# Turning Q and K by DMA in their natural layout, with the scores one unit later, in a fused cross-attention and ternary feed-forward kernel

## The chip, the cores and the metric

The kernel runs on one core of one Trainium2 chip. The metric is the device time of the whole program in microseconds (us). Three runs of the kernel before took 794.29, 794.48 and 796.94 us; their median is 794.48 us.

## What is computed

The reference takes x of 16 x 64 x 512 (1024 rows, called latents) and a context of the same shape. It does one layer of two parts:

```
kv    = concat(context, layernorm(x))                  # 128 rows for each of 16 batches
q     = rms_norm(layernorm(x) @ Wq) * q_norm_w         # 32 heads of 128
k     = rms_norm(kv @ Wk) * k_norm_w                   # 8 key/value heads of 128
v     = kv @ Wv
probs = softmax(q . k / sqrt(128))                     # over 128 keys
x     = x + (probs @ v) @ Wo
h     = layernorm(x), rounded to 8 bit per row
x     = x + quant(silu(h @ tern(w_gate)) * (h @ tern(w_up))) @ tern(w_down)    # 512 -> 1376 -> 512
```

`tern` rounds a weight matrix to -1, 0 or 1 by the mean of its absolute values. The attention keeps float32 accuracy: each operand of a product is split into a high part and a low part, and the product is three matmuls (high by high, high by low, low by high).

## The kernel before, in words

**Units.** The work of the attention is cut into 64 units (`UNITS`): 8 rounds, one for each key/value head with its 4 query heads, times 8 tiles of two batches (128 latent rows and twice 128 key rows). Unit `n` is tile `j = n % 8` of round `n // 8`. Every engine has its own program with a function `step(n, ...)`; the first and the last round are written out, and the six rounds between them are a hardware loop. Order within an engine is the order in the code, and semaphores hold the engines together.

**TensorE (PE), L1094 to L1148.** Within `step(n)`: the K and V product of unit n into bank `b_kv` (two groups of 12 matmuls, one for each batch); between the two groups `transpose_q(n-1)`, four float32 transposes of `qn` into bank `b_qt`; then `pv(n-2)` (6 matmuls), `scores(n-1)` (12 matmuls in float16), the Q product of unit n into `b_q` (12 matmuls of 512 columns); then two float32 transposes of `kn` into `b_kt`; then `out_product(n-2)` (12 matmuls of 512 columns into `b_o`) and `transpose_p(n-1)` (four transposes of the probabilities into `b_pt`). In the first round the latents are transposed as well (`transpose_lat`).

**ScalarE (ACT), L459 to L494.** It writes the high parts: `high_pt`, `split_w` (a piece of the next round's weights), `high_qt` (float16, with a reordering of the heads), the squares of K, `v_hi`, `high_ot`, the exponentials `exps(n-1)`, the squares of Q, and `kt_hi` (float16, scaled by the normalisation weights `wk`, a value per partition). In the middle rounds it also sums the absolute values of a feed-forward weight piece.

**VectorE (DVE), L723 to L760.** It writes the low parts and the rest: `low_pt`, `low_qt`, `row_max`, `norm_k` (`kn`), `low_ot`, `low_v`, `normalise`, `split_w`, the product of Q by its inverse length (`qn`, L753), `kt_lo` (L757), `add_out`. `q_norm_w` and `k_norm_w` are multiplied into one weight, which is applied to K after its transposition.

**GpSimd (POOL), L351 to L363** computes the inverse lengths: a sum and a power for K (`k_power`) and for Q (`q_power`), on 2 and 4 values per partition.

**SyncE (SP), L250 to L303** issues all DMAs from one queue: in each unit of the middle rounds one load of 320 KB for the next round's weights (L262), which waits until an older piece has been split, and one of 176 KB for the sums (L297). From unit 57 on, ternary weights are loaded, scaled by ACT and clipped by DVE (`tern`, 24 turns of 352 KB).

**The drain and the feed-forward.** After unit 63 the last products of the attention are interleaved with the feed-forward of tile 0 (L1241 to L1261). The gate and up products of a chunk go to `b_kv` and `b_qt`, or to `b_q` and `b_s`. Eight feed-forward tiles follow, each on all engines.

## Time and profile before

| What | us |
|---|---|
| Median of three runs | 794.48 |
| Span of the profiled execution, from its first to its last instruction | 793.4 |
| PE busy in this span | 776.6 (98%) |
| DVE busy | 536.2 (68%) |
| ACT busy | 534.6 (67%) |
| POOL busy | 175.3 (22%) |

The page of the profiled execution gives its span and no further time of it; the median of the runs lies 1.1 us above this span. The granted TensorE clock is 1.000 of full speed over the span. Matmuls are pipelined, so the profile shows one that starts before the one ahead has ended; the distance from start to start is what a matmul costs in a row of matmuls. A busy share of 98% on PE therefore tells that it is hardly ever empty, not how fast it is.

### The profile page before, as it was taken

How to read it: one execution, taken by the hardware profiler on the slowest of the kernel's cores; microseconds unless marked ns; L12 is line 12 of the kernel's file. 1: busy time of each engine (PE TensorE's matmuls, PEld its weight loads, DVE VectorE, ACT ScalarE, POOL GpSimd, SP SyncE). 2: the span in 40 equal slices, each digit the busy share in tenths (PEclk: the TensorE clock that was granted, in tenths of full speed). 3: DMA queues.
4: the chain of work that ended last, by engine and by line, in shares of the span. 5: the costliest groups of instructions: out<-in, count | busy, mean ns of one | idle time of the engine just before them, and what ended most of it. 6: DMA issues, size and time to landing. Idle time of an engine off the chain costs nothing.

```text
span 793.4 us, 15799 instructions
## 1 busy us (share of the span) xinstructions
PE 776.6 (98%) x5400; PEld 675.3 (85%) x5400; DVE 536.2 (68%) x1089; ACT 534.6 (67%) x1891; POOL 175.3 (22%) x314
## 2 busy tenths in 40 slices
PE   7899999999999999999999999999999999999997
PEld 6798899988899888999888998889998889986663
DVE  6887666566666665665666666656666578888995
ACT  5766666666666666666666666666666587877885
POOL 2332212222212222122222222221222212211110
PEclk9999999999999999999999999999999999999999
DMA  6231021111011110111111111101110223220001
GB/s 248 71 117 34 28 68 52 52 43 59 28 51 51 51 51 29 48 42 60 51 39 37 51 51 51 51 17 60 51 51 26 74 92 105 82 89 1 28 26 54
DMA packets 23216, 45.12 MB, mean 57 GB/s; under 512 B 2576, under 2 KB 8848, under 8 KB 23184
## 3 DMA queue, kind: packets, MB, share of 16 engines
q1 hardware_dynamic: 23184, 44.71, 17.4%
q8 instruction: 18, 0.29, 0.2%
q14 instruction: 14, 0.11, 0.0%
HBM read 42.60 MB, written 2.10 MB: 56 GB/s over the span
## 4 chain that ended last, share of the span: by engine, by line
PE 92%; DVE 4%; ACT 2%; POOL 1%; DMA 1%; issue 1%; SPq 0%; DVEq 0%; ACTq 0%; POOLq 0%
PE b_q L1041 8%; PE b_o L1043 7%; PE b_kv L1041 7%; PE b_kv L1043 7%; PE b_q L1043 7%; PE b_kv L1042 7%; PE b_o L1041 7%; PE b_o L1042 7%; PE b_q L1042 7%; PE b_pt L1083 3%; PE b_qt L1091 3%; PE b_ot L1041 2%; PE b_ot L1042 2%; PE b_s L1041 2%; PE b_ot L1043 2%; PE b_o L1216 2%
## 5 line engine op out<-in xcount | busy, mean ns | idle before, releaser
L1041 PE MATMUL b_kv<-w_parts,kvt_hi 128*128 (+1 forms) x512 | 154.8, 302 | 1.2 <-DVE kvt_lo L669 1.2
L1043 PE MATMUL b_kv<-w_parts,kvt_lo 128*128 (+1 forms) x512 | 144.5, 282 | 0.0
L455 ACT ACTIVATE prob<-b_s,s_neg,wstat 128x128 f32<-128x128 f32 x256 | 114.0, 455 | 45.2 <-DVE s_neg L688 44.9
L1042 PE MATMUL b_kv<-w_parts,kvt_hi 128*128 (+1 forms) x512 | 144.3, 282 | 0.0
L1041 PE MATMUL b_o<-w_parts,ot_hi 128*128 (+1 forms) x256 | 105.4, 412 | 0.2 <-DVE ot_lo L705 0.2
L1041 PE MATMUL b_q<-w_parts,kvt_hi 128*128 (+1 forms) x256 | 105.3, 411 | 0.2 <-DVE w_parts L641 0.2
L1043 PE MATMUL b_o<-w_parts,ot_lo 128*128 (+1 forms) x256 | 100.9, 394 | 0.0
L1043 PE MATMUL b_q<-w_parts,kvt_lo 128*128 (+1 forms) x256 | 100.6, 393 | 0.0
L1042 PE MATMUL b_q<-w_parts,kvt_hi 128*128 (+1 forms) x256 | 100.2, 391 | 0.0
L1042 PE MATMUL b_o<-w_parts,ot_hi 128*128 (+1 forms) x256 | 100.2, 391 | 0.0
L429 ACT ACTIVATE pt_hi<-b_pt 128x512 fp32r<-128x512 f32 x64 | 38.3, 599 | 90.0 <-PE b_pt L1083 90.0
L1041 PEld LDWEIGHTS b_kv<-w_parts,kvt_hi 128*128 128x128 f32 x512 | 97.5, 190 | 1.4 <-issue 1.4
L1042 PEld LDWEIGHTS b_kv<-w_parts,kvt_hi 128*128 128x128 f32 x512 | 97.8, 191 | 0.0
L686 DVE TENSOR_REDUCE s_max<-b_s 128x4 f32<-128x512 f32 x64 | 44.2, 691 | 79.0 <-PE b_s L1043 77.9
L1043 PEld LDWEIGHTS b_kv<-w_parts,kvt_lo 128*128 128x128 f32 x512 | 97.3, 190 | 0.0
L753 DVE TENSOR_TENSOR qn<-b_q,q_r 128x512 f32<-128x512 f32 x64 | 44.3, 692 | 72.5 <-POOL q_r L363 72.5
L361 POOL TENSOR_TENSOR q_v<-q_ss,rms_eps 128x4 f32<-128x4 f32 x64 | 31.4, 491 | 239.6 <-ACT sq_junk L487 239.6
L355 POOL TENSOR_TENSOR k_v<-k_ss,rms_eps 128x2 f32<-128x2 f32 x64 | 14.0, 218 | 277.8 <-ACT sq_junk L434 277.8
L679 DVE TENSOR_TENSOR qt_lo<-b_qt,qt_hi 128x512 f16<-128x512 f32 x64 | 44.3, 692 | 40.8 <-ACT qt_hi L444 40.6
L487 ACT ACTIVATE sq_junk<-b_q 128x128 f32<-128x128 f32 x256 | 67.4, 278 | 2.2 <-PE b_q L1043 2.2
L363 POOL TENSOR_TENSOR q_r<-q_v,half 128x4 f32<-128x4 f32 x64 | 65.9, 1029 | 5.0
L434 ACT ACTIVATE sq_junk<-b_kv 128x128 f32<-128x128 f32 x128 | 34.3, 274 | 45.7 <-PE b_kv L1043 45.7
(148 smaller groups left out, 1964.5 us busy)
## 6 DMA issues: line engine op xcount, KB each, us to landing
raw<-w_attn SPq DMA_DIRECT2D x56, 320.0 KB, 2.9
raw<-w_ffn SPq DMA_DIRECT2D x48, 176.0 KB, 2.7
raw<-w_ffn SPq DMA_DIRECT2D x24, 352.0 KB, 3.5
w_raw<-w_attn SPq DMA_DIRECT2D x8, 320.0 KB, 6.9
acc<-x SPq DMA_DIRECT2D x8, 256.0 KB, 3.6
raw<-ctx_t SPq DMA_DIRECT2D x8, 256.0 KB, 3.7
y<-res SPq DMA_DIRECT2D x8, 256.0 KB, 2.0
norm_row<-norm_w SPq DMA_DIRECT2D x1, 128.0 KB, 5.0
```

What stands on the lines that cost most here:

```text
L361: pool.tensor_tensor(q_v[:, :], q_ss[:, :], rms_eps[:, :], ALU.add).then_inc(q_sum_done, 1)
L363: pool.tensor_tensor(q_r[:, :], q_v[:, :], half[:, :], ALU.pow).then_inc(q_r_done, 1)
L429: act.activation(pt_hi[:, :], b_pt[:, :], ACT.Copy).then_inc(pt_hi_done, 1)
L434: i = act.activation(sq_junk[:, b, :], b_kv[:, 2 * b * HD:(2 * b + 1) * HD], ACT.Square, scale=1.0 / LIFT, accum_out=k_ss[:, b:b + 1])
L455: e = act.activation(prob[:, i, :], b_s[:, i * P:(i + 1) * P], ACT.Exp, bias=s_neg[:, i:i + 1], scale=s_scale, accum_out=p_sum[:, i:i + 1])
L487: i = act.activation(sq_junk[:, 2 + h, :], b_q[:, h * HD:(h + 1) * HD], ACT.Square, scale=1.0 / LIFT, accum_out=q_ss[:, h:h + 1])
L679: dve.tensor_tensor(qt_lo[:, :].rearrange("p (b h t) -> p h b t", b=2, h=HPG), b_qt[:, :].rearrange("p (h b t) -> p h b t", b=2, h=HPG), q ...
L686: dve.tensor_reduce(s_max[:, :], b_s[:, :].rearrange("p (i k) -> p i k", i=4), AX.X, ALU.max).then_inc(max_done, 1)
L753: dve.tensor_tensor(qn[:, :, :], b_q[:, :].rearrange("p (h d) -> p h d", h=HPG), q_r[:, :].rearrange("p (h o) -> p h o", o=1).to_broadcast ...
L1041: pe.matmul(dst, hi, rhi, start=first, stop=False)
L1042: pe.matmul(dst, hi, rlo, start=False, stop=False)
L1043: return pe.matmul(dst, lo, rhi, start=False, stop=last)
```

## The change

- `kn` and `qn` are no longer transposed by PE. The low and high float16 parts are made in natural layout, in `ks` (128 rows x 512) and `qs` (128 rows x 1024): DVE writes the high part with a cast copy (`norm_k`, `norm_q`), POOL the low part with a subtraction (`low_k`, `low_q`).
- SP turns them with `dma_start_transpose`: `turn_k` in one DMA of 128 KB into `kt` (two buffers), `turn_q` in two DMAs of 128 KB, one for each batch, into `qt` (one buffer). `turn_q(n)` waits for the scores of unit n-1, since these read `qt`.
- The normalisation weight is now a row (`wrow`) and is applied by DVE in natural layout, in two instructions per unit (`kn`).
- `scores` moves from unit n-1 to n-2 within `step(n)`, and with it `row_max`, `exps`, `normalise` and `transpose_p`; `pv`, `out_product`, `high_pt`, `low_pt`, `high_ot`, `low_ot` and `add_out` move from n-2 to n-3. `v_hi` and `v_lo` get four buffers instead of two. `norm_q(n-1)` runs at the start of DVE's `step(n)`, not at the end of `step(n-1)`.
- The loop of SP is written out. The loads of a unit are issued one unit ahead, between `turn_q(n-1)` and `turn_k(n)`, and so are the ternary loads of the last round.
- The second products of the feed-forward (up) get two banks of their own (`b_up`), which the removal of `b_kt` and `b_qt` leaves free; `b_s` serves for the transposes of `xq`.
- In the drain one more unit of scores, probabilities and output is done after unit 63, in another order with the feed-forward chunks of tile 0.

The core of the diff:

```
 PE, step(n)
-                    if b == 0 and (not peeled or n >= 1):
-                        transpose_q(n - 1)
                 i.then_inc(kv_mm, 1)
+                if not peeled or n >= 3:
+                    pv(n - 3, j - 3)
                 if not peeled or n >= 2:
-                    pv(n - 2, j)
-                if not peeled or n >= 1:
-                    scores(n - 1)
+                    scores(n - 2, j - 2)
...
-                pe.wait_ge(kn_done, n + 1)
-                for b in range(2):
-                    i = pe.transpose(b_kt[:, b * P:(b + 1) * P], kn[:, b, :], ident[:, :])
-                i.then_inc(kt_mm, 1)
...
+                if not peeled or n >= 3:
+                    out_product(n - 3, n0 if j >= 3 else n0 - TILES)
                 if not peeled or n >= 2:
-                    out_product(n - 2, n0 if j >= 2 else n0 - TILES)
-                if not peeled or n >= 1:
-                    transpose_p(n - 1)
+                    transpose_p(n - 2)

 PE, scores
-                pe.wait_ge(qt_lo_done, n + 1)
-                pe.wait_ge(kt_lo_done, n + 1)
+                pe.wait_ge(qt_in, n * 32 + 32)
+                pe.wait_ge(kt_in[j % 2], landed(n, j, 16))
+                need(pe, exp_done, n)

 SP
+            def turn_q(n):
+                sp.wait_ge(qs_lo_done, n + 1)
+                need(sp, s_mm, n)
+                for b in range(2):
+                    sp.dma_start_transpose(qt[:, b, :, :],
+                                           qs[b * NQ:(b + 1) * NQ, :, :].rearrange("p a c -> p (a c)")).then_inc(qt_in, 16)
+            def turn_k(n, j):
+                sp.wait_ge(ks_lo_done, n + 1)
+                need(sp, s_mm, n - 1)
+                sp.dma_start_transpose(kt[:, j % 2, :, :], ks[:, :, :].rearrange("p a c -> p (a c)")).then_inc(kt_in[j % 2], 16)
...
+            def load_for(n):
+                j = n % TILES
+                load_w(n - j + TILES, j)
+                need(sp, abs_done, n - TILES - 1)
+                sp.dma_start(raw[:, 2 + j % 2, 0:ABS_CH],
+                             w_ffn[:, (n - TILES) * ABS_CH:(n - TILES + 1) * ABS_CH]).then_inc(abs_in[j % 2], 16)
+            load_for(TILES)
+            for n in range(TILES, UNITS - TILES):
+                turn_q(n - 1)
+                if n + 1 < UNITS - TILES:
+                    load_for(n + 1)
+                turn_k(n, n)

 POOL
+            def low_k(n):
+                pool.wait_ge(ks_hi_done, n + 1)
+                pool.tensor_tensor(ks[:, 1, :], kn[:, :, :].rearrange("p b d -> p (b d)"), ks[:, 0, :],
+                                   ALU.subtract).then_inc(ks_lo_done, 1)
+            def low_q(n):
+                pool.wait_ge(qs_hi_done, n + 1)
+                pool.tensor_tensor(qs[:, 1, :], qn[:, :, :].rearrange("p h d -> p (h d)"), qs[:, 0, :],
+                                   ALU.subtract).then_inc(qs_lo_done, 1)
...
                 for j in range(TILES):
+                    low_q(n0 + (j - 1))
                     k_power(n0 + j)
+                    low_k(n0 + j)
                     q_power(n0 + j)

 DVE
+            def norm_q(n):
+                dve.wait_ge(q_r_done, n + 1)
+                need(dve, qs_lo_done, n)
+                dve.tensor_tensor(qn[:, :, :], b_q[:, :].rearrange("p (h d) -> p h d", h=HPG),
+                                  q_r[:, :].rearrange("p (h o) -> p h o", o=1).to_broadcast([P, HPG, HD]),
+                                  ALU.mult).then_inc(qn_done, 1)
+                dve.wait_ge(qn_done, n + 1)
+                if not (isinstance(n, int) and n < 1):
+                    dve.wait_ge(qt_in, n * 32)
+                dve.tensor_copy(qs[:, 0, :], qn[:, :, :].rearrange("p h d -> p (h d)")).then_inc(qs_hi_done, 1)
...
-                if not peeled or n >= 1:
-                    low_qt(n - 1)
+                    norm_q(n - 1)
...
+                for b in range(2):
+                    dve.scalar_tensor_tensor(out=kn[:, b, :], in0=b_kv[:, 2 * b * HD:(2 * b + 1) * HD],
+                                             scalar=k_r[:, b:b + 1], in1=wrow[:, :],
+                                             op0=ALU.mult, op1=ALU.mult).then_inc(kn_done, 1)
+                dve.wait_ge(kn_done, n * 2 + 2)
+                dve.tensor_copy(ks[:, 0, :], kn[:, :, :].rearrange("p b d -> p (b d)")).then_inc(ks_hi_done, 1)

 ACT, step(n)
-                if not peeled or n >= 1:
-                    high_qt(n - 1)
...
-                act.wait_ge(kt_mm, n + 1)
-                act.activation(kt_hi[:, :], b_kt[:, 0:2 * P], ACT.Copy, scale=wk).then_inc(kt_hi_done, 1)
```

## Rows read from the trace of the kernel before

**Rows 1.** The page: busy time of each engine, and the chain that ended last by engine.

```profile
PE 776.6 (98%) x5400; PEld 675.3 (85%) x5400; DVE 536.2 (68%) x1089; ACT 534.6 (67%) x1891; POOL 175.3 (22%) x314
...
PE 92%; DVE 4%; ACT 2%; POOL 1%; DMA 1%; issue 1%; SPq 0%; DVEq 0%; ACTq 0%; POOLq 0%
```

**Rows 2.** Busy us (and instructions) of each engine in five windows, then clock, DMA share, GB/s.

```profile
31.26:42.60 11.34, 9.99 (x67) 8.58 (x67) 10.00 (x22) 7.11 (x27) 4.11 (x7) 1.00 0.06 14
...
42.60:53.94 11.34, 11.34 (x82) 10.18 (x81) 9.67 (x20) 7.77 (x28) 3.22 (x9) 1.00 0.45 149
...
300.00:400.00 100.00, 100.00 (x697) 89.46 (x695) 62.71 (x121) 64.96 (x255) 22.76 (x37) 1.00 0.14 46
...
688.50:699.40 10.90, 10.90 (x77) 9.79 (x76) 9.07 (x23) 8.59 (x28) 2.27 (x4) 1.00 0.32 100
...
710.40:721.00 10.60, 9.66 (x72) 7.25 (x71) 9.26 (x21) 8.62 (x19) 1.03 (x4) 1.00 0.00 0
```

**Rows 3.** Timeline of PE in one unit: start, us, line, operation, output<-inputs.

```profile
302.72 0.39 PE L1043 MATMUL b_q<-w_parts,kvt_lo 128*128 x1
...
302.95 0.38 PE L1137 MATMUL b_kt<-ident,kn 128*128 128x128 f32 x2
...
303.09 0.48 PE L1041 MATMUL b_o<-w_parts,ot_hi 128*128 x1
...
303.40 0.39 PE L1042 MATMUL b_o<-w_parts,ot_hi 128*128 x1
...
306.28 0.36 PE L1041 MATMUL b_kv<-w_parts,kvt_hi 128*128 x1
...
310.39 0.23 PE L1041 MATMUL b_s<-kt_hi,qt_hi 128*128 128x128 f16 x1
...
311.04 0.48 PE L1041 MATMUL b_q<-w_parts,kvt_hi 128*128 x1
```

**Rows 4.** The chain that ended last, in order of time: start, us, what.

```profile
98.48 0.44 PE b_pt L1083 x4
...
100.34 0.44 PE b_qt L1091 x4
...
109.41 0.44 PE b_pt L1083 x4
```

**Rows 5.** Groups of DVE: form xcount | busy us, mean ns | idle before.

```profile
L679 DVE TENSOR_TENSOR qt_lo<-b_qt,qt_hi 128x512 f16<-128x512 f32 x64 | 44.3, 692 | 40.8 <-ACT qt_hi L444 40.6
...
L757 DVE SCALAR_TENSOR_TENSOR kt_lo<-b_kt,wstat,kt_hi 128x256 f16<-128x256 f32 x64 | 30.4, 476 | 0.0
...
L694 DVE TENSOR_TENSOR kn<-b_kv,k_r 128x256 f32<-128x256 f32 x64 | 27.1, 423 | 1.4 <-issue 0.9
...
L885 DVE TENSOR_SCALAR xq<-xn 128x512 bf16<-128x512 f32 x8 | 3.3, 414 | 0.0
```

**Rows 6.** Groups of ACT, same columns.

```profile
L444 ACT ACTIVATE qt_hi<-b_qt 128x512 f16<-128x512 f32 x64 | 38.1, 596 | 37.6 <-PE b_qt L1091 37.6
...
L493 ACT ACTIVATE kt_hi<-b_kt,wstat 128x256 f16<-128x256 f32 x64 | 31.5, 492 | 0.0
```

**Rows 7.** Groups of POOL: its power for K, its one wide operation.

```profile
L357 POOL TENSOR_TENSOR k_r<-k_v,half 128x2 f32<-128x2 f32 x64 | 45.2, 706 | 5.0
...
L327 POOL TENSOR_SCALAR_AFFINE_SELECT ident<-ident 128x128 f32<-128x128 f32 x1 | 0.3, 292 | 0.2 <-POOL ident L324 0.2
```

**Rows 8.** DMA issues: form xcount, KB each, median us from issue to landing.

```profile
raw<-w_attn SPq DMA_DIRECT2D x56, 320.0 KB, 2.9
...
y<-res SPq DMA_DIRECT2D x8, 256.0 KB, 2.0
...
norm_row<-norm_w SPq DMA_DIRECT2D x1, 128.0 KB, 5.0
```

**Rows 9.** Timeline of PE in the first units, idle time before in brackets.

```profile
22.04 0.66 PE L1091 MATMUL b_qt<-ident,qn 128*128 128x128 f32 x4 [1.25 <-DVE qn L753]
...
42.79 0.36 PE L1041 MATMUL b_kv<-w_parts,kvt_hi 128*128 128x256 f32 x1
```

More of the change, by code:

```diff
@@ L171, in bank @@
             return es.enter_context(nc.psum_tensor(name, [P, 512], F32))
-        b_kv, b_q, b_kt, b_qt, b_s, b_pt, b_ot, b_o = (
-            bank(f"b_{x}") for x in ("kv", "q", "kt", "qt", "s", "pt", "ot", "o"))
+        b_kv, b_q, b_s, b_pt, b_ot, b_o = (bank(f"b_{x}") for x in ("kv", "q", "s", "pt", "ot", "o"))
+        b_up = es.enter_context(nc.psum_tensor("b_up", [P, 2, 512], F32))
+        b_lat = b_up[:, 0, :]
+        b_fsum = b_up[:, 1, 0:3]
+        b_xqt = b_s[:, 0:HID // 2].bitcast(BF16)
         def sems(names):
@@ L216, in need, with landed @@
                 eng.wait_ge(s, count)
+        def landed(n, j, each):
+            return (n - j % 2) * (each // 2) + each
         def w_cols(n0, lo, c0, width):
@@ new lines, in _, with load_tern @@
+            load_for(TILES)
[4 more added lines that the diff above has]
+                turn_k(n, n)
+            def load_tern(turns):
+                for t in turns:
+                    if t < 4:
+                        sp.wait_ge(w_lo_done, UNITS)
+                        sp.wait_ge(abs_done, ABS_N)
+                    else:
+                        sp.wait_ge(t_clipped, t - 3)
+                    sp.dma_start(raw[:, t % 4, :], w_ffn[:, t * TCH:(t + 1) * TCH]).then_inc(tern_in[t % 4], 16)
@@ L308, in store @@
+            load_tern(range(4))
+            for n in range(UNITS - TILES, UNITS):
+                turn_q(n - 1)
+                if n >= T_FIRST:
+                    load_tern(range(max(4, 3 * (n - T_FIRST) + 3), 3 * (n - T_FIRST) + 6))
+                turn_k(n, n)
+            turn_q(UNITS - 1)
+            load_tern(range(3 * (UNITS - T_FIRST) + 3, TURNS))
             def store(t0, j):
@@ L371, in _ @@
                 if n >= 1:
+                    low_q(n - 1)
                     k_power(n)
+                low_k(n)
                 q_power(n)
@@ L382, in _ @@
                 k_power(n)
+                low_k(n)
                 q_power(n)
+            low_q(UNITS - 1)
             with pool.Fori(1, TILES // 2) as pair:
@@ L1179, in gate_up @@
                     pe.wait_ge(h_done, 4 * t + (c - 1))
-                for w, b in ((0, (b_kv, b_q)[c % 2]), (1, (b_qt, b_s)[c % 2])):
+                for w, b in ((0, (b_kv, b_q)[c % 2]), (1, b_up[:, c % 2, :])):
                     for k in range(KC):
```

294 lines of the change are left out of this document (136 added, 158 removed).

## Prediction, before the changed kernel was run

> **What bounds the kernel now.** The page comes first. It gives PE as busy for 98% of the span and as 92% of the chain that ended last; DVE, the next in the chain, has 4% [rows 1]. The windows then tell whether that is one picture or an average. In the middle rounds PE is never idle in 100 us, while DVE works 62.7 us, ACT 65.0 and POOL 22.8; in the last round DVE is at 9.07 of 10.90 us; at the start (31.26 to 42.60) DVE is at 10.00 of 11.34 us and PE at 9.99, and in the drain DVE is at 9.26 of 10.60 us [rows 2]. So the 61 units from unit 3 on are bound by PE, and the ends about equally by DVE. The timeline of PE tells what a unit consists of [rows 3], and the chain gives its length: the transposes of the probabilities start at 98.48 and 109.41, a period of 10.93 us [rows 4]. 64 of these are 700 us of 793.4, and what shortens PE's list in a unit shortens the kernel as long as everyone else keeps the pace.
>
> **The PE part.** The four transposes of Q take 0.44 us of the chain each unit [rows 4]; that includes the slower first matmul behind them. Those of K: the last Q matmul starts at 302.72 and the transposes at 302.95, so such a matmul costs 0.23. The first output matmul starts at 303.09 and the second at 303.40 [rows 3]. Without the transposes they would start at 302.95 and 303.18, so 0.22 us go. Together 0.66 us, and a new period of 10.93 - 0.66 = 10.27 us. Over 64 units: **-42.2 us**. Nothing is added on PE.
>
> **What must keep a pace of 10.27 us.** I lay out the new unit with time 0 at the start of the K/V product (306.28 in the old unit). Scores ended at 311.04 - 306.28 = 4.76; without the Q transposes they run from about 3.65 to 4.3 [rows 3]. Q then ends at 7.2, the output product at 9.95, the probabilities' transposes at 10.27.
>
> *DVE.* `qt_lo` (0.69) and `kt_lo` (0.48) go; `kn` (0.42) becomes two instructions of half the width [rows 5]. The trace has no such cast copies. The nearest row is the one-input operation from float32 to 2 byte with 512 columns, 0.41 us [rows 5]; as bounds for the copy of Q I take 0.3 and 0.69 (the two-input width), value 0.41, and for K's half the width 0.28. Two half-width `kn` lie between 0.42 and 2 x 0.42; I take 0.56. Change: -0.69 - 0.48 - 0.42 + 0.41 + 0.28 + 0.56 = -0.34 us with busy time 6.85 of 10.93 before [rows 2]. The bounds give -0.6 to +0.4. In order (0.7 for 512 columns, 0.4 for 256, as in [rows 5]): low P 0.9 to 1.6, `norm_q` to 2.7, row maximum 4.4 to 5.4, low O to 6.1 (PE wants it at 7.2), `norm_k` and its copy to 7.0, low V to 7.4, normalise to 8.4 (PE wants it at 9.95), weight split to 9.2, `add_out` after the output product. Each deadline keeps 1 us or more. In the last round up to three ternary turns and the row statistics come on top (9.07 of 10.90 now [rows 2]); 9.07 less 0.34 in 10.27 is 85%, with less slack in order.
>
> *ACT* loses 0.60 and 0.49 us [rows 6] and gains nothing: 7.1 becomes 6.0 per unit.
>
> *POOL* gets two wide subtractions. Its one wide row has one input: 128 columns in 0.29 us [rows 7]. From it 512 columns are 1.2 us, 256 are 0.6; below, DVE's 0.69 for this width; above, twice my value for the second input, 2.4 and 1.2. What waits: `low_q` stands ahead of `k_power`, which `norm_k` needs. `low_q` starts at 2.75 with 1.2 ends at 3.95, the sum and the power (0.71 [rows 7], with the sum 0.9) at 4.9; DVE asks for it at 6.1. With 2.4 it is there at 6.1, still in time. Cost 0; without this cover each further us on POOL is a us on `norm_k`, of which 1.5 are absorbed ahead of the probabilities' transposes.
>
> *SP and the DMAs.* Per unit three turns of 128 KB are added in the one queue. `turn_q(n)` can be issued when `scores(n-1)` have ended (4.3, they read the one `qt`) and must have landed when `scores(n)` start at 3.65 + 10.27 = 13.9: a window of **9.6 us** for both, two loads behind them. DVE's cast copy of the next Q asks for the landing at 12.6 already, but has 1.7 us of idle time before the next row maximum. `turn_k` is issued at about 7.7, behind `low_k`, and is wanted 16 us later. The loads ahead of it wait for the split of a piece two units back, which has happened, so SP is not held by them; they take 2.9 us to land and have six. The trace shows no turning DMA. Nearest rows: 256 KB out of SBUF in 2.0 us, and 128 KB in short rows in 5.0 us, beside other loads [rows 8]. Bounds per turn 2.0 and 5.0; in a row two are 2.5 to 10.0. I take 3 each and 5 for the pair, since both ends of a turn lie in SBUF as one end of the 2.0 row does, but its rows are short. That is half the window: hidden, cost 0. At the upper bound it is not (rival 2).
>
> The Trainium skill speaks on both sides here. "Advanced Engine Details and Errata", section "X-Bar Transpose (TRN2)", holds that such DMAs are about as fast as plain ones; by it the sum stays. "VectorE: DVE Perf Modes", section "The three transpose paths", gives 1309 ns for a 128 x 128 square by DMA against 390 on TensorE; that is the side of rival 2. No row here decides between them.
>
> **The ends.** With everything a unit later, PE lacks one unit of pv, scores, output product and probabilities at the start (6 matmuls at half of 0.23, scores 0.65, 12 x 0.23, transposes 0.44 [rows 3, 4]: 4.6 us) and has it in the drain. At the start that work would have been cheap to lose: PE waits 1.25 us for `qn` in unit 1 [rows 9], and unit 3 starts only at 42.79 [rows 9]. By DVE's list (it loses row maximum, normalise, low P, low O, `add_out`: 3.8 us) I get unit 3 at about 37 instead of the 40.8 that three shorter units give: 3.5 us gained. The drain gets 4.6 us of PE work and 3.8 + 0.4 of DVE work, at 87% of DVE busy already [rows 2], so it grows by 4.6. Net +1.1. The own banks for the up product save at most the wait of a chunk for the scores' bank, 0 to 0.5; I take 0.
>
> **Sum.** 793.4 - 42.2 + 1.1 = 752.3 us of span, and with the 1.1 us between span and median 753.4. **Forecast 753 us** (-5.2%).
>
> **Rivals.**
>
> *1. DVE bounds the first and last round* (chance 0.14). For it: 10.00 of 11.34 and 9.07 of 10.90 us [rows 2], with in-order waits between. Against it: its list gets shorter, and those rounds had PE without a gap from 42.6 on. Then the 13 units of these rounds after the start keep their length and the drain loses 2 us more: 753 + 13 x 0.66 + 2 = 764 us.
>
> *2. The turn of Q becomes the loop* (chance 0.21). `scores(n-1)` end, SP issues the two turns, `scores(n)` wait for them. For it: one buffer, one queue, three turns and two loads per unit, and the 5.0 us of the short-row DMA [rows 8]. Against it: the DMA share is 0.14 [rows 2], and the 2.0 us row. The loop is the pair's landing plus 0.65 for the scores and about 0.4 for issue and semaphores. It stalls from 9.3 us per pair and costs more than the old period from 9.9 on. At the upper bound the pair takes 10.0: a period of 11.05, so 753 + 62 x 0.78 = 801 us, slower. If K's turn queues as well, 15.0 per unit: 753 + 62 x 4.7 = 1044 us. By the skill's 1309 ns, 12 squares per unit would be 15.7 us, the same end.
>
> *3. The latency grows, but only partly shows* (chance 0.08): POOL's subtractions near twice my upper value, or a pair of 9.6 us. Half the gain stays: 753 + 21 = 774 us.
>
> *4. The change doesn't do what it says* (chance 0.02): what PE saves is given back at once by another wait each unit, 0.66 us: 794.
>
> **How the numbers follow.** The forecast has 0.55, rivals 0.14, 0.21, 0.08 and 0.02. The forecast's own range is 747 to 761 (bounds of the ends and the copies). For 8 in 10 I take 745 to 800, which leaves out most of rival 2. Within 0.5% (4 us) of 794.5 counts as no change, about what a measurement of this kernel can tell. Faster by over 0.5%: forecast, rivals 1 and 3: 0.77. Same: 0.04 (rival 4 and a pair of about 9.9 us). Slower: 0.19.
>
> **What would show it.** Right: transposes of the probabilities 10.27 us apart, PE without idle time from unit 3 on, b_s never waiting for a DMA, both turns of Q landing within 9 us of their issue. Rival 1: idle time of PE before b_kv or b_o in units 3 to 7 and 56 to 63 alone. Rival 2: PE idle before b_s in each unit, released by the turn into `qt`, a period over 10.9 us, SP waiting for nothing else. Rival 3: DVE's `kn` waiting for `k_r`. The sum is wrong if a matmul at the joints I shortened (first K/V group to second, Q to output) keeps its longer distance, or if the drain grows by more than 8 us.

## The result, and the profile after

| | before | after |
|---|---|---|
| median | 794.48 us | 765.88 us (763.93 to 765.98, 4 runs) |
| span of the profiled execution | 793.4 us | 764.2 us |
| forecast | | 753 us, own range 747 to 761, range 745 to 800 |

The ratio is 0.9628, 95% interval 0.9611 to 0.9644: 3.7% faster, where 5.2% was forecast. The direction and the mechanism in the middle rounds are those of the forecast. The span is 11.9 us longer than the 752.3 of the sum, and the time lies 5 us above the forecast's own range. It lies near rival 1's 764 us, but that is a coincidence of sums: the last round gave back 2.2 us, where the rival had 8.6 for both rounds, and most of the rest lies in the drain.

First the page of the changed kernel, which answers to [rows 1]:

```profile
PE 740.2 (97%) x5016; PEld 638.0 (83%) x5016; DVE 533.2 (70%) x1151; ACT 465.2 (61%) x1763; POOL 295.8 (39%) x442
...
PE 85%; DVE 6%; ACT 3%; DMA 2%; POOL 2%; issue 1%; SPq 1%; DVEq 0%; POOLq 0%; ACTq 0%
```

PE gave up 36.4 us of busy time, DVE 3.0, ACT 69.4; POOL took on 120.5. PE's share of the chain fell from 92% to 85%: the ends now weigh more. The windows (same columns as [rows 2]) and the chain (as [rows 4]) of the changed kernel show the middle, the start, a unit of the last round and the drain:

```profile
300.00:400.00 100.00, 100.00 (x682) 89.42 (x682) 65.20 (x138) 59.73 (x259) 41.97 (x60) 1.00 0.40 90
...
31.26:42.60 11.34, 9.42 (x76) 8.33 (x74) 10.78 (x26) 6.14 (x25) 7.39 (x10) 1.00 0.52 132
...
632.20:643.00 10.80, 10.76 (x72) 9.31 (x72) 9.78 (x22) 7.96 (x26) 5.62 (x10) 1.00 0.53 137
...
667.35:711.16 43.81, 36.57 (x235) 25.42 (x234) 31.36 (x74) 26.91 (x53) 5.54 (x14) 0.92 0.10 25
```

```profile
91.67 0.44 PE b_pt L1152 x4
...
101.90 0.44 PE b_pt L1152 x4
...
603.58 0.44 PE b_pt L1152 x4
614.14 0.44 PE b_pt L1152 x4
...
667.35 0.44 PE b_pt L1152 x4
```

In the middle PE still has no idle time in 100 us, and a unit takes 10.23 us where it took 10.93 [rows 4]. If all 64 units did so it would be 44.5 us. The whole span shrank by 29.2, so some 15 us were given back elsewhere: in the drain above all. From the transposes that close the step of unit 63 to the matching chunk of the feed-forward (at 742.01 and 711.16) the kernel before took 31.47 us, the changed one 43.81. The same stretch of the kernel before:

```profile
710.54:742.01 31.47, 29.00 (x206) 19.83 (x204) 27.72 (x64) 24.50 (x43) 4.17 (x12) 1.00 0.00 1
```

What the new operations cost (form xcount | busy us, mean ns | idle before; the last group is DMA issues with the median us to landing, as [rows 8]):

```profile
L743 DVE CAST qs<-qn 128x512 f16<-128x512 f32 x64 | 27.3, 427 | 6.7
L762 DVE CAST ks<-kn 128x256 f16<-128x256 f32 x64 | 18.8, 294 | 5.1
L756 DVE SCALAR_TENSOR_TENSOR kn<-b_kv,k_r,wrow 128x128 f32<-128x128 f32 x128 | 38.5, 343 | 1.9 <-issue 1.6 <-POOL k_r L402 0.3
...
L418 POOL TENSOR_TENSOR qs<-qn,qs 128x512 f16<-128x512 f32 x64 | 76.9, 1202 | 173.4 <-DVE qs L743 173.4
L413 POOL TENSOR_TENSOR ks<-kn,ks 128x256 f16<-128x256 f32 x64 | 43.2, 675 | 129.2 <-DVE ks L762 129.2
...
qt<-qs SPq DMA_TRANSPOSE x128, 2.7
...
kt<-ks SPq DMA_TRANSPOSE x64, 3.4
```

The bounded costs were near their chosen values: copies 0.43 and 0.29 (0.41 and 0.28 forecast), `kn` 38.5 / 64 = 0.60 for the pair (0.56), POOL 1.20 and 0.68 (1.2 and 0.6), a turn of Q 2.7 us and of K 3.4 (3). SP's queue in one unit of the changed kernel (start, us, line):

```profile
301.12 2.51 SPq L280 DMA_TRANSPOSE qt<-qs  x2
303.68 0.57 SPq L266 DMA_DIRECT2D raw<-w_attn  x1
304.30 0.43 SPq L325 DMA_DIRECT2D raw<-w_ffn  x1
304.82 1.19 SPq L287 DMA_TRANSPOSE kt<-ks  x1
```

The prediction had no term for this: each turn holds SP for 1.2 to 1.3 us, where a load takes 0.43 to 0.57. It cost nothing in the middle, as SP has 4.7 us of issue in 10.23; at the start it did (experiment 4).

### The profile page after: what moved, and what is told of

It reads as the page before. It is cut to its first block, busy times and chain, and to the rows that moved or that the text cites. A ratio compares the mean times of both kernels' runs of the same rounds, so it can differ in the third digit from the quotient of the medians.

```text
span 764.2 us, 15462 instructions
## 1 busy us (share of the span) xinstructions
PE 740.2 (97%) x5016; PEld 638.0 (83%) x5016; DVE 533.2 (70%) x1151; ACT 465.2 (61%) x1763; POOL 295.8 (39%) x442
## 4 chain that ended last, share of the span: by engine, by line
PE 85%; DVE 6%; ACT 3%; DMA 2%; POOL 2%; issue 1%; SPq 1%; DVEq 0%; POOLq 0%; ACTq 0%
PE b_o L1100 8%; PE b_o L1102 7%; PE b_o L1101 7%; PE b_q L1100 7%; PE b_kv L1100 7%; PE b_kv L1101 7%; PE b_kv L1102 7%; PE b_q L1102 7%; PE b_q L1101 7%; PE b_pt L1152 4%; PE b_o L1264 2%; PE b_ot L1100 2%; PE b_s L1100 2%; PE b_ot L1101 2%; PE b_ot L1102 2%; PE b_s L1102 2%
## 5 line engine op out<-in xcount | busy, mean ns | idle before, releaser
L1100 PE MATMUL b_kv<-w_parts,kvt_hi 128*128 (+1 forms) x512 | 149.7, 292 | 2.0 <-DVE kvt_lo L725 2.0
L1101 PE MATMUL b_kv<-w_parts,kvt_hi 128*128 (+1 forms) x512 | 144.4, 282 | 0.0
L418 POOL TENSOR_TENSOR qs<-qn,qs 128x512 f16<-128x512 f32 x64 | 76.9, 1202 | 173.4 <-DVE qs L743 173.4
L1100 PE MATMUL b_o<-w_parts,ot_hi 128*128 (+1 forms) x256 | 101.8, 398 | 6.8 <-DVE ot_lo L771 6.5
L1101 PE MATMUL b_o<-w_parts,ot_hi 128*128 (+1 forms) x256 | 100.7, 393 | 0.0
L413 POOL TENSOR_TENSOR ks<-kn,ks 128x256 f16<-128x256 f32 x64 | 43.2, 675 | 129.2 <-DVE ks L762 129.2
L498 ACT ACTIVATE sq_junk<-b_kv 128x128 bf16<-128x128 f32 x128 | 34.1, 272 | 86.5 <-PE b_kv L1102 86.5
L787 DVE TENSOR_TENSOR acc<-b_o,acc 128x512 f32<-128x512 f32 x64 | 44.1, 690 | 59.7 <-PE b_o L1102 59.7
L543 ACT ACTIVATE sq_junk<-b_q 128x128 bf16<-128x128 f32 x256 | 67.3, 280 | 3.4 <-PE b_q L1102 3.4
L1100 PEld LDWEIGHTS b_o<-w_parts,ot_hi 128*128 128x128 f32 x256 | 48.6, 190 | 20.4 <-DVE ot_lo L771 7.9
```

What stands on the lines that cost most here:

```text
L413: pool.tensor_tensor(ks[:, 1, :], kn[:, :, :].rearrange("p b d -> p (b d)"), ks[:, 0, :], ALU.subtract).then_inc(ks_lo_done, 1)
L418: pool.tensor_tensor(qs[:, 1, :], qn[:, :, :].rearrange("p h d -> p (h d)"), qs[:, 0, :], ALU.subtract).then_inc(qs_lo_done, 1)
L498: i = act.activation(sq_junk[:, b, :], b_kv[:, 2 * b * HD:(2 * b + 1) * HD], ACT.Square, scale=1.0 / LIFT, accum_out=k_ss[:, b:b + 1])
L543: i = act.activation(sq_junk[:, 2 + h, :], b_q[:, h * HD:(h + 1) * HD], ACT.Square, scale=1.0 / LIFT, accum_out=q_ss[:, h:h + 1])
L787: dve.tensor_tensor(acc[:, at:at + HID], b_o[:, :], acc[:, at:at + HID], ALU.add).then_inc(acc_done, 1)
L1100: pe.matmul(dst, hi, rhi, start=first, stop=False)
```

## The experiments

The kernel before was measured beside them; its medians were 794.90 to 795.31 us. Ratios are against it. x1, x2, x3 and x10 are edits of the changed kernel itself, the rest build on the better order of x1.

**1. The changed kernel again (x0)**, as a base for the others.

> The changed kernel once more, as the base line for the others of this call. Its first measurement was 765.9 us; its profile had a granted clock of 0.71 for 11 us in the drain and of 0.74 in the last stage. Theory A (the clock falls after the 3.0 us in which PE waits in the drain, in every execution): 765 to 767 us, and again a stretch at the low level from about 683 us on. Theory B (the low stretches are chance): the profile shows the clock at 1.00 in at least one of the two places, and the drain's output product takes 2.8 us instead of 5.3.

Measured 764.72 us (762.88 to 767.29, 5 runs), ratio 0.9618 (0.9596 to 0.9641). It scatters by 4.4 us; two places of that scatter are named below. The profiled execution has the low clock in the drain again (product 4.29 us, 684.13 to 688.42), as theory A had it, but not in the last product.

**2. The drain's order on ACT (x1).** In the changed kernel's drain PE waits 3.00 us for the low part of O of unit 62, and the output product behind it crawls. Timeline of PE there, idle time in brackets:

```profile
682.63 0.79 PE L1100 MATMUL b_o<-w_parts,ot_hi 128*128 128x512 f32 x1 [3.00 <-DVE ot_lo L771]
...
684.08 0.63 PE L1100 MATMUL b_o<-w_parts,ot_hi 128*128 128x512 f32 x1
...
687.92 0.79 PE L1152 MATMUL b_pt<-ident,prob 128*128 128x128 f32 x4
```

DVE is named, but ACT's timeline tells who is late. The copy of O's high part, which `ot_lo` subtracts, stands behind four exponentials that wait for the row maximum of unit 63:

```profile
679.50 0.46 ACT L514 ACTIVATE prob<-b_s,s_neg,wstat 128x128 f32<-128x128 f32 x1 [1.62 <-DVE s_neg L749]
...
681.25 0.60 ACT L508 ACTIVATE ot_hi<-b_ot 128x512 fp32r<-128x512 f32 x1
```

```diff
             high_pt(UNITS - 2)
-            exps(UNITS - 1)
             high_ot(UNITS - 2)
+            exps(UNITS - 1)
```

> One swap on ScalarE in the drain: the high part of O of unit 62 ahead of the exponentials of unit 63. Theory: in the changed kernel O's high part stands behind exponentials that wait for a row maximum which is made from later scores, so PE waits 3.0 us before the output product of unit 62, and the clock is low for that product (5.3 us instead of 2.8). With the swap PE waits about 1.2 us there and the clock stays up: 762 us, 4 less than the changed kernel. Rival (VectorE's list bounds the drain, the order on ScalarE only shifts who waits): within 1 us of the changed kernel.

Measured 761.07 us (760.81 to 761.52), ratio 0.9567 (0.9554 to 0.958). The same place of PE, and the drain as a window:

```profile
681.79 0.50 PE L1100 MATMUL b_o<-w_parts,ot_hi 128*128 128x512 f32 x1 [1.41 <-DVE ot_lo L771]
```

```profile
668.10:707.80 39.70, 33.96 (x237) 23.51 (x234) 31.48 (x74) 26.87 (x53) 5.60 (x14) 1.00 0.11 28
```

The product takes 2.88 us (681.79 to 684.67) in place of 5.29, the clock of the drain is 1.00 in place of 0.92, and the idle time of PE falls from 43.81 - 36.57 = 7.24 to 39.70 - 33.96 = 5.74 us. One swap of two lines is worth 3.65 us, and the scatter shrinks to 0.7. The rival fell.

**3. Is the low clock a matter of the idle time (x10)?** The kernel of experiment 1, with work nobody reads in the gap.

```diff
             pv(UNITS - 2, UNITS - 2)
+            for k in range(20):
+                pe.transpose(b_pt[:, k % 4 * P:(k % 4 + 1) * P], ones[:, :], ident[:, :])
             out_product(UNITS - 2, last_round)
```

> The changed kernel with 20 transposes of a constant square (float32, 0.11 us each by the four of the probabilities in 0.44 us) on PE between pv(62) and the output product of unit 62, where PE is idle for 3.00 us waiting for ot_lo. They are read by nobody. Theory (the idle time lets the granted clock fall, and the output product behind it runs in part at the lower level: 5.3 us in the profile of the changed kernel and 4.3 us in its second one, against 2.8): with PE busy for 2.2 of the 3.0 us the product takes 2.8 to 2.9 us, the wait for ot_lo still ends at the same time, and the kernel takes 1.5 to 2.5 us less than the changed one (764.72 to 765.88): 762.5 to 763.5. Rival A (the fall has another cause, the ends of the rounds or the matmuls ahead of it): product 4.3 to 5.3 us as before, time unchanged. Rival B (the dummies end later than ot_lo comes): up to 0.3 us more.

Measured 763.63 us (763.22 to 765.36, 4 runs), ratio 0.9606 (0.959 to 0.9622). PE in the gap:

```profile
686.32 0.50 PE L1100 MATMUL b_o<-w_parts,ot_hi 128*128 128x512 f32 x1 [0.82 <-DVE ot_lo L771]
...
689.18 0.60 PE L1152 MATMUL b_pt<-ident,prob 128*128 128x128 f32 x4
```

The product takes 2.86 us at full clock although `ot_lo` is as late as before (from the first matmul of pv 3.97 us, 682.35 to 686.32; 680.16 to 684.13 in x0). In this trace the filled gap kept the clock up, as in the theory. The total gained 1.1 us against x0, where 1.5 to 2.5 were expected, and the intervals of the two ratios overlap, so the size is not settled by the times: the profiled execution was the slowest of the four, and in it PE waits 2.82 us in unit 3 and takes 4.41 us for that output product (49.01 to 53.42) too, a second place where the executions differ. Whether the clock falls is not set by the length of one gap alone. Behind the drain's unfilled gap of 3.00 us it fell in all four traces that have one (the changed kernel, x0, x2 and x3: 4.29 to 5.29 us for the product). Behind the gap of 1.41 us it fell in one trace (experiment 12: 4.45 us, 679.53 to 683.98) and stayed up in seven. And behind a gap of 2.96 us in the step of unit 3 of x6 it stayed up (48.26 to 51.11, 2.85 us). So the gap is part of the cause, and what else decides is open.

**4. A load behind the turn (x2).** At the start PE waits 1.83 us before the output product in the step of unit 3 (at 46.93). It waits for `ot_lo`, and behind that stands ACT, which waits 2.91 us for a context tile (to 44.15). SP issues that load at 39.27, behind the turns of Q and K, two weight loads and a load of x, and it takes 4.86 us to land, though its buffer was free from 30.7 on.

```diff
-                if t >= 1 and t + 2 < TILES:
+                if t == 1:
                     load_ctx(t + 2)
                 if t >= 1:
                     turn_q(t - 1)
+                if t >= 1 and t + 3 < TILES:
+                    load_ctx(t + 3)
```

> The context load of the first round is issued right behind the turn of Q, ahead of the turn of K and the weight loads; nothing else. Theory: in unit 3 ScalarE waits until 44.1 us for a context load that SyncE issues only at 39.3 although its buffer is free from 30.7; PE waits 1.8 us for O's low part behind it. With the early issue unit 4 starts 2 us sooner and the kernel takes 764 us. Rival (VectorE is the bound of the first units, at 9.5 of 10 us): no change, 766.

Measured 763.12 us (761.74 to 765.42), ratio 0.9599 (0.958 to 0.9619). The load is issued at 37.40 and the wait is gone: the transposes of the probabilities in the steps of units 2 and 3 are 10.68 us apart (38.64 to 49.32) where they were 12.26 in x0 (38.97 to 51.23). That is the 1.6 us of the medians. The ratios' intervals overlap; the trace carries this verdict.

**5. The PE work put back (x3).** Six transposes of a constant square are added per unit, in place of the four of Q and two of K, in units 8 to 63. Everything else stays as changed.

```diff
+                    if b == 0 and (not peeled or n >= TILES):
+                        for h in range(HPG):
+                            pe.transpose(b_up[:, 0, h * P:(h + 1) * P], ones[:, :], ident[:, :])
...
+                if not peeled or n >= TILES:
+                    for b in range(2):
+                        pe.transpose(b_up[:, 0, b * P:(b + 1) * P], ones[:, :], ident[:, :])
```

> The changed kernel with six float32 transposes per unit put back on PE in units 8 to 63 (four between the two halves of the K/V product, two behind the Q product), of constants into a free bank that nobody reads; the turning DMAs stay. Theory (the whole gain is the PE time of the transposes, the rest of the change costs nothing in the middle): 56 x 0.66 to 0.70 = 37 to 39 us more, 803 to 805 us, and a period of 10.93 us. Rival (part of the gain comes from the longer distances and the shorter lists of ScalarE and VectorE): less than 30 us more.

Measured 803.15 us (801.25 to 806.78, 4 runs), ratio 1.0106 (1.0077 to 1.0135): 38.4 us more than x0, 0.69 per unit, and the period is 10.94 us again (301.02, 311.97 and 322.91 in the chain). So the gain is PE's list: with the old length of that list, what the change does to DVE, ACT and POOL brings nothing. The last round then has no longer units either (10.94 to 10.95 us). The kernel is then 8 us slower than the one before (795.29): the price of the ends, with the gain of units 0 to 7 left in.

**6. The turns doubled (x4).** Rival 2 had a chance of 0.21; how near was it?

```diff
             def turn_q(n):
...
+                junk_turn(n, 0, NQ, 1024)
+                junk_turn(n, 1, NQ, 1024)
                 for b in range(2):
...
+                junk_turn(n, 0, P, 512)
                 sp.dma_start_transpose(kt[:, j % 2, :, :], ...
```

> This kernel has the drain order of x1_drain (761.07 us there). In units 8 to 54 (47 units) each transposing DMA of Q and K has a second one of the same shape ahead of it in SP's queue, which turns data nobody uses. So four transposing DMAs stand where the pair of Q stood, and the real ones come behind the others. In the changed kernel a pair of Q is issued in 2.5 us, a transposing DMA lands 2.7 us after its issue, and the window from scores(n-1) to scores(n) is about 9.6 us. Theory (the turns are hidden, the window is only half used): issue 5.0 us, landing at about 6.5 us, still inside 9.6: time within 1 us of x1_drain's 761, period of the middle units 10.24. Rival A (the queue of turns is close to the bound, the room is less than I reckon): PE waits before b_s in each of the 47 units; a pair that lands 2.5 us later than it must costs 47 x 1 us or more, 808 us and up. Rival B (the bytes collide with loads or with the other engines' access to SBUF): DVE's or ACT's instructions get longer by some per cent and the period grows by 0.1 to 0.3 us without a wait for qt: 766 to 775 us.

Measured 762.56 us (762.18 to 762.84, 4 runs), ratio 0.9588 (0.9569 to 0.9606). Window 300 to 400 of this kernel:

```profile
300.00:400.00 100.00, 100.00 (x684) 89.58 (x683) 65.43 (x139) 59.78 (x259) 42.26 (x60) 1.00 0.61 127
```

PE still has no idle time, the period is 10.24, DVE, ACT and POOL work as long as in the changed kernel within 0.3 us of 100, with the DMA share at 0.61 in place of 0.40. Of the 1.2 us that it is behind x1 ahead of the last round (595.16 against 593.96 for the same transposes), 0.5 lies at the start (51.02 against 50.56), where no turn was added, and 0.7 in two single units of 10.45 and 10.76 us (113.21 to 123.66 and 174.82 to 185.58); the others take 10.22 to 10.24. The median is 1.5 us above x1's, a little more than the theory's 1 us. Rivals A and B of this run fell.

**7. Three times the turns, in a chain (x8).** Two extra turns per real one, each pair written to one place.

```diff
-                for _ in range(1):
+                for _ in range(2):
                     need(sp, j_in[i], junk_n[i])
```

> As x4_double (762.56 us, middle period 10.24), but two extra turns ahead of each real one in units 8 to 54, so nine transposing DMAs per unit in place of three. It asks where the room ends and what ends it. In x4_double SP takes 5.1 us to issue the four around Q, 2.5 us for the two around K and 1.0 us for the two loads, 8.6 of 10.24 us. Theory (SP's issue of a transposing DMA, 1.25 us each, ends the room, not the transfer): 9 x 1.25 + 1.0 = 12.3 us plus 0.1 to 0.5 us of waits, a period of 12.4 to 12.8 us; 47 x 2.2 to 2.6 = 103 to 120 us more than x1_drain's 761: 864 to 881 us, with SP's queue issuing without a break. Rival (the window from scores(n-1) to scores(n) ends it: the pair comes after four extra turns, so the issue takes 7.5 us and the landing 2.7 us more from the last issue's start, about 9.0 to 9.5 us, inside 9.6 us, and K's turns lie beside the rest): 762 to 775 us.

Measured 1114.93 us (2 runs), ratio 1.4028 (1.4 to 1.4056), period 17.7: neither expectation. An extra turn had to wait for the one before it to land, since both write to the same place. The chain of waits of this kernel shows it:

```profile
413.52 2.68 DMA raw<-kvt_hi
...
416.21 1.20 SPq L285
...
417.45 2.77 DMA raw<-kvt_hi
...
420.24 1.20 SPq L285
```

This was a fault of the experiment, but it shows on one queue what rival 2 feared: where a turn waits for the landing of another, it costs 3.9 to 4.0 us and not 1.2. PE was idle for 5.0 to 5.2 us before each scores, and its clock in 400 to 500 was 0.82.

**8. Three times the turns, without the chain (x11).** The extra turns alternate between two places.

```diff
-                junk_turn(n, 0, NQ, 1024)
-                junk_turn(n, 1, NQ, 1024)
+                for i in (0, 1, 0, 1):
+                    junk_turn(n, i, NQ, 1024)
...
-                junk_turn(n, 0, P, 512)
+                for i in (0, 1):
+                    junk_turn(n, i, P, 512)
```

> In x8_triple (1114.9 us, period 17.74) an extra turn into the same place waited for the one before it to land: 2.7 us each, six times a unit, so it showed a chain of my own making. Here the same six extra turns per unit (units 8 to 54) go to two places by turns, so that an extra turn waits at most 0.3 us for the last but one. Theory (SP's issue of a transposing DMA ends the room): 9 x 1.25 + 1.0 us of loads = 12.3, with 0.3 to 1.5 us of waits a period of 12.6 to 13.8 us, 47 x 2.4 to 3.6 = 113 to 169 us above x1_drain's 761: 874 to 930 us, and SP idle for less than 1.5 us per unit. Rival (only the window of Q counts): period 10.24 to 10.5, 762 to 775 us. Rival B (the transfers queue at the DMA engines: at 0.61 busy in x4_double, 0.22 more than in x1_drain, they would be at about 0.83 by the same step): the landing of a turn grows from 2.7 to 4 us or more.

Measured 892.91 us (2 runs), ratio 1.123 (1.1197 to 1.1262). SP's queue over one unit, and PE where it waits:

```profile
410.47 5.20 SPq L285 DMA_TRANSPOSE raw<-kvt_hi  x4
415.72 2.59 SPq L295 DMA_TRANSPOSE qt<-qs  x2
418.35 0.58 SPq L267 DMA_DIRECT2D raw<-w_attn  x1
418.97 0.43 SPq L343 DMA_DIRECT2D raw<-w_ffn  x1
419.51 2.51 SPq L285 DMA_TRANSPOSE raw<-kvt_hi  x2
422.06 1.27 SPq L304 DMA_TRANSPOSE kt<-ks  x1
```

```profile
419.84 0.23 PE L1120 MATMUL b_s<-kt,qt 128*128 128x128 f16 x1 [0.74 <-DMA qt<-qs]
```

SP issues from 410.47 to 423.33 almost without a break, and the next unit's turns begin at 423.44: 12.97 us per unit, 9 issues of about 1.25 and two loads. The landing is still 2.7 us and the DMA share 0.66, so the engines that move the data are not the bound. The room ends by SP's issue, between six turns per unit (x4: 8.6 us of issue in 10.24) and nine.

**9. Work off DVE in the last round, onto POOL (x5).** The second pass of the ternary clip of turns 0 to 20.

```diff
+            def tern_low(turns):
+                for t in turns:
+                    pool.wait_ge(t_clipped, t + 1)
+                    pool.tensor_scalar(w_tern[:, t * TCH:(t + 1) * TCH], ..., -1.0, None,
+                                       ALU.max).then_inc(t_done, 1)
```

> Drain order of x1_drain, and in the last round the second of the ternary clip's two passes of each turn (max with -1, 704 columns, 0.33 us on DVE) is done by POOL for the first 21 turns. Theory (DVE bounds the last round: 9.78 of 10.80 us busy in order, units 10.6 apart instead of 10.24): DVE loses 1.0 us per unit, the units of the last round come back to about 10.25, six to seven units x 0.35 = 2.1 to 2.5 us less than x1_drain: 758.7 us. POOL gets 3 x about 1.6 us (estimate from its 128 columns in 0.29 us) on top of about 6 of 10.6. Rival A (ACT's or PE's own work sets 10.6): nothing changes, 761. Rival B (POOL in order delays low_q or the powers behind the clips): units of the last round get longer than 10.6, 763 or more.

Measured 774.32 us (772.28 to 775.03, 4 runs), ratio 0.9737 (0.9718 to 0.9757): 13 us slower than x1, rival B, at a larger size than it had. POOL's timeline:

```profile
640.48 6.28 POOL L424 TENSOR_SCALAR w_tern<-w_tern 128x704 bf16<-128x704 bf16 x3
646.74 1.17 POOL L418 TENSOR_TENSOR qs<-qn,qs 128x512 f16<-128x512 f32 x1
```

A pass takes 2.1 us on POOL (1.6 expected, 0.33 on DVE), and the low part of Q stands behind three of them, as do the powers for K. DVE then waits 3.68 us before `kn` (650.08), and PE 2.80 us for the normalised probabilities (652.66).

**10. Work off DVE, onto nobody (x6).** The kernel leaves out the second pass of the clip, but for 2 of 704 columns, so its feed-forward weights are not all ternary.

```diff
-                    dve.tensor_scalar(w_tern[:, t * TCH:(t + 1) * TCH], w_tern[:, t * TCH:(t + 1) * TCH], -1.0, None,
+                    dve.tensor_scalar(w_tern[:, t * TCH:t * TCH + 2], w_tern[:, t * TCH:t * TCH + 2], -1.0, None,
```

> Drain order of x1_drain; the second pass of the ternary clip is left to 2 of 704 columns for all 24 turns (this leaves out part of the quantisation of the feed-forward weights). DVE loses about 0.25 us per turn, 0.75 us per unit in the last round and nothing is added anywhere. Theory (DVE's list bounds the last round): period there 10.24 to 10.3 instead of 10.6, and 0.5 us in the drain: 758 to 759 us. Rival (another engine or a wait sets 10.6): 760.5 to 761, period still 10.6. If x5_ternpool is slower than this one, the difference is the price of putting the pass on POOL.

Measured 759.98 us (758.81 to 760.55, 4 runs), ratio 0.9557 (0.9538 to 0.9575). By the chain the units of the last round are 10.23 apart (604.91, 615.14, 625.37, ... 656.07), where the changed kernel has 10.56 (603.58, 614.14, 624.71). So DVE holds PE there. (What is taken out ahead of low O is 0.28 us behind the cast copy of Q and 0.17 ahead of it.) Its profiled execution reaches the last probabilities 1.7 us earlier than x1's (666.37 against 668.10) although its start was 0.55 us later (51.11 against 50.56). The medians moved by 1.1 us, inside the intervals.

**11. Both reorderings (x7)**, those of x1 and x2 together.

> The two reorderings together: high_ot(62) ahead of exps(63) on ACT, and the load of the context tile of unit t+3 issued right behind the turn of Q. Alone they gave -3.65 us (x1_drain) and -1.6 us (x2_ctx) against the changed kernel (764.72). They lie 600 us apart, so they should add: 759.5 us, no wait before b_o in units 3 and 4, and the output product of unit 62 in 2.9 us. Rival (the start's gain is given back before the drain, since the last round waits for DVE): 760.5 to 761.

Measured 760.27 us (758.78 to 761.01), ratio 0.9558 (0.9541 to 0.9575). The waits of unit 3 and of the drain are gone in the trace; against x1 the median gains 0.8 us, half of what was expected and inside the intervals. The rival, that the start's gain is given back before the drain, is not what the trace shows: the kernel is 2.25 us ahead of x1 at the step of unit 57 (601.95 against 604.20) and 2.15 at the end. Of its five runs the two with a granted clock of 1.000 took 758.78 and 759.42 us, the three with 0.995 took 760.27 to 761.01; so the missing part goes with the clock, at a place that no trace shows.

**12. DVE's order in the last round (x12).** In x7 two ternary turns stand on DVE between the cast copy of Q and the row maximum, and low O follows it. DVE, POOL and then PE of that kernel:

```profile
637.40 1.93 DVE L909 TENSOR_SCALAR w_tern<-raw 128x704 bf16<-128x704 f32 x2
639.25 0.58 DVE L913 TENSOR_SCALAR w_tern<-w_tern 128x704 bf16<-128x704 bf16 x2
639.75 0.68 DVE L749 TENSOR_REDUCE s_max<-b_s 128x4 f32<-128x512 f32 x1
...
640.60 0.68 DVE L773 TENSOR_TENSOR ot_lo<-b_ot,ot_hi 128x512 fp32r<-128x512 f32 x1
```

```profile
637.56 1.38 POOL L420 TENSOR_TENSOR qs<-qn,qs 128x512 f16<-128x512 f32 x1 [3.11 <-DVE qs L745]
```

```profile
640.94 0.39 PE L1104 MATMUL b_q<-w_parts,kvt_lo 128*128 128x512 f32 x1
...
641.34 0.50 PE L1102 MATMUL b_o<-w_parts,ot_hi 128*128 128x512 f32 x1
```

The step from the last Q matmul to the first output matmul is 0.40 us, where it is 0.23 in the middle; no idle time is shown for it. The product behind it takes 2.89 us where it takes 2.73.

```diff
-                     mid=sums if n == UNITS - TILES else lambda: tern(turns_of(n)[:2]),
-                     late=lambda: x_work(n))
+                     mid=sums if n == UNITS - TILES else lambda: tern(turns_of(n)[:1]),
+                     late=lambda: (tern(turns_of(n)[1:2]), x_work(n)))
```

> x7_drainctx (760.27 us) with one of the three ternary turns of each unit of the last round moved on DVE from ahead of the row maximum to behind the normalisation of the probabilities; nothing is taken away. In x7_drainctx two turns (2.5 us) stand ahead of the row maximum, low O ends at 641.28 and PE starts the output product at 641.34, 0.40 us behind the start of its last Q matmul where 0.23 is the distance without a wait; in x6_noclip, with less work ahead, it is 0.23 and the unit 10.23 instead of 10.6. Theory (it is the order of DVE's list, not its sum of 9.8 to 10.0 us in 10.23, that holds PE in the last round): low O is ready 1.2 us earlier, units of the last round come to 10.23 to 10.35, 7 x 0.25 to 0.33 = 1.8 to 2.3 us less than x7_drainctx: 758.0 to 758.5 us. Rival (the sum bounds: DVE is full, and the wait moves from the output product to the transposes of the probabilities or to pv): units stay at 10.5 to 10.6, 760 to 760.5 us.

Measured 758.70 us (757.49 to 760.15), ratio 0.9539 (0.9526 to 0.9552), the lowest median of all, though its interval overlaps those of x7 and x6; the trace carries the verdict. PE in the last round of this kernel:

```profile
633.44 0.60 PE L1154 MATMUL b_pt<-ident,prob 128*128 128x128 f32 x4
...
643.68 0.60 PE L1154 MATMUL b_pt<-ident,prob 128*128 128x128 f32 x4
...
654.53 0.66 PE L1154 MATMUL b_pt<-ident,prob 128*128 128x128 f32 x4
```

Units come 10.24 us apart up to 643.68, with nothing taken from DVE; then 10.85 and 11.01, where x7 has 10.64 and 10.89, so what was won is partly given back where the quantisation of the first two inputs comes on top; whether by its place in the list or by DVE's sum was not tried. For the units with the ternary turns alone it is what stands ahead of low O in order, not the sum: DVE is busy for 27.5 us in the three of them up to 643.68, and for 27.9 us in the same three of x7.

What stands there is longer than the prediction knew. The first pass of a ternary turn has this mean in the changed kernel, and this in the kernel before:

```profile
L907 DVE TENSOR_SCALAR w_tern<-raw 128x704 bf16<-128x704 f32 x24 | 18.6, 801 | 0.0
```

```profile
L851 DVE TENSOR_SCALAR w_tern<-raw 128x704 bf16<-128x704 f32 x24 | 11.9, 520 | 0.1
```

17 of the 24 take 0.52 us as before. The other seven, one in each step of units 57 to 63, take 1.49 us: they begin while POOL makes the low part of Q and end 0.4 us behind it. In x7 above, the pair takes 1.93 us and POOL's subtraction ends at 638.94 within it; in the kernel before such a pair takes 0.95. In x12 another pass stands beside the subtraction, and it is that one that is stretched, from 0.34 us:

```profile
637.74 1.18 DVE L913 TENSOR_SCALAR w_tern<-w_tern 128x704 bf16<-128x704 bf16 x1
```

So POOL's new subtraction costs DVE 0.84 to 0.97 us a unit, ahead of the row maximum and low O. That is more than the 0.45 us that experiment 10 took out there, after which the units came at 10.23; by this estimate the stretch alone would account for the longer units of the last round. No run has the last round without it.

## Why the prediction was right and wrong

**The PE part: right.** -0.66 us per unit was forecast, 10.27 for the period; it is 10.23 to 10.24, -0.69 to -0.70. The shortened joints went to the distance I gave them. Experiment 5 shows it as a cause: the same work put back costs 0.69 us per unit.

**What must keep the pace: right, in the middle.** PE never waits there, and every estimated duration lay within 0.1 us of its value except the turns, of Q with 2.7 us and of K with 3.4 where 3 was taken. The DMA share reached 0.40. The turn of Q as "half the window" was right by landing: four turns in place of two still fit (experiment 6). The step missed SP's side: I counted two loads and three turns in one queue and gave no turn a duration on SP. It is SP's issue, at 1.25 us a turn, that would end the room first (experiment 8). The Trainium skill says in "Advanced Engine Details and Errata", section "X-Bar Transpose (TRN2)", that transposing DMAs are as fast as plain ones. The trace agrees only roughly, and by the landing: 2.7 us for a turn of 128 KB, beside 2.0 for a plain 256 KB out of SBUF and 3.4 for a load of 320 KB. The 1309 ns per 128 x 128 square that the Trainium skill has in "VectorE: DVE Perf Modes", section "The three transpose paths", do not add up square by square here: a turn holds four squares and lands in 2.7 us, and nine turns in 12.97 us are 0.36 us a square. Rival 2 fell.

**Rival 1: true in the last round, in part.** PE was not to wait in the first and last round, since DVE's list gets shorter. Behind the step of unit 57 the period is 10.56 and not 10.24, though the page of PE shows almost no idle time (10.76 of 10.80). The wait hides in the joint before the output product. Experiment 10 removes it by taking work away, experiment 12, up to the step of unit 61, by order. From unit 57 to 63 the kernel takes 63.77 us (603.58 to 667.35), where the sum had 65.55 of before less 6 x 0.66 = 61.6: 2.2 us lost. The forecast had put a unit of DVE at 85% and not at what stands ahead of low O in order, and it had POOL's subtractions cost DVE nothing, where one stretches a ternary pass by 0.97 us. In the first round a unit takes 10.63 us (49.78 to 60.41), but that is not this rival: PE has four more transposes there, of the latents, and the same units took 11.34 before, so they gave up 0.71 like the others.

**The start: right up to unit 3, about 2.1 us short in it.** Unit 3 starts at 37.40, forecast about 37 (37.3 by the sum). Then that step takes 12.80 us (the transposes at 36.98 and 49.78) where the sum had 11.34 - 0.66 = 10.68. Its output product waits 1.83 us, by a context load issued behind turns and weight loads. That is the queue that I should have walked through: the turns were costed by their landing and not by what they push back on SP. Experiment 4 moves the load and the wait goes.

**The drain: this is the step that failed.** It was to grow by 4.6 us of PE work; it grew by 43.81 - 31.47 = 12.34. By the windows PE's busy time grew from 29.00 to 36.57, its idle time from 2.47 to 7.24. In x1, with the clock at 1.00, busy is 33.96. So the sum is:

| | us |
|---|---|
| added PE work at full clock, 33.96 - 29.00 (forecast 4.6) | 4.96 |
| the same work at the lower clock, 36.57 - 33.96 | 2.61 |
| PE's idle time that ACT's order makes, 7.24 - 5.74 | 1.50 |
| PE's idle time that stays in x1, 5.74 - 2.47 | 3.27 |

The work itself was right. What was missing is that in a drain the units no longer overlap: each of the added steps (P, pv, output product) waits for the ACT and DVE steps ahead of it, 0.3 to 1.4 us each. "The drain grows by its PE work" holds only where others' work fits beside it. The sum said itself that it would fail above 8 us.

**The end and the account.** The last down product took 4.22 us at a lower clock in this execution and 2.54 in x0 to x2, x4, x6, x7 and x10: 1.7 us that did not recur. The 11.9 us of span are then, within rounding: start +0.1, the step of unit 3 +2.1, the 54 steps from there to unit 57 -1.8 (0.03 less each than the sum had), last round +2.2, drain +7.7, last product +1.7. The b_up banks saved nothing that shows, as taken.

## What to carry to other kernels

A unit's gain on the bounding engine is read from the joints of its timeline and comes out to a few hundredths; the ends must be laid out instruction by instruction, for every engine in order, since a pipeline made one step deeper pays its waits there in full. A transposing DMA is costed twice, by its landing and by the time it holds the queue that issues it; everything behind it in that queue is late by the second. Where a wait names one engine, look who feeds that engine: the cheapest gain here (3.65 us) was a swap on a third one, and work moved to an engine with 60% idle time can still be the most expensive edit (13 us) when it stands ahead of what everyone needs. And an operation given to an idle engine can lengthen one of a busy engine that runs beside it; its price is to be looked for there too.

## What the runs showed of the hardware

- A transposing DMA of 128 KB (64 x 1024 or 128 x 512 in 2 bytes) holds SP's queue for 1.19 to 1.28 us, where a load takes 0.33 to 0.58; the landing of Q's turns stays at 2.7 us with the DMA share at 0.40, 0.61 and 0.66.
- The granted clock fell to its lower level behind the gaps of the drain: the window 667.35 to 711.16 has 0.92, and 684.10 to 688.50 has 0.52, about the lower of the two levels (1.2 GHz), with the matmuls 0.43 us apart in place of 0.23. With the gap filled (experiment 3) it stayed up. It fell in the profiled execution of x12 behind a gap of 1.41 us, and not in those of x1 and x7 behind the same, and it did not fall in x6 behind one of 2.96 us in the step of unit 3.
- While POOL makes its 512-column subtraction out of SBUF (1.37 us), a one-input pass of DVE over 704 columns that starts beside it takes 1.49 us in place of 0.52 (2-byte from float32), or 1.18 in place of 0.34 (2-byte). Seven passes in the changed kernel's last round show it, and seven in x12's. A pass that had begun before the subtraction kept its 0.52 us.
- POOL takes 2.1 us for one pass over 704 columns in 2 bytes that DVE does in 0.33, and 1.20 us for a two-input subtraction over 512 columns; DVE's two-input operations of this width take 0.68 to 0.69.
